# Attention scores from float32r high/low stacks: two heads in the row halves of TensorE, a causal mask added by matmul, and maxima over two PSUM banks

## The chip, the core and the metric

The kernel runs on one core of a Trainium2 chip. The metric is the time on the device in microseconds (us), the median of several executions. Each execution covers the whole layer: loading the inputs, attention, the feed-forward part and storing the output.

## What is computed

The reference is one pre-norm transformer layer on x of shape (1, 1024, 256) in float32, with 16 heads of 16 elements:

```python
xn = layernorm(x)
xq = rope((xn @ Wq.T + bq).reshape(b, s, H, D))
xk = rope((xn @ Wk.T + bk).reshape(b, s, H, D))
xv = (xn @ Wv.T + bv).reshape(b, s, H, D)
scores = einsum('bqhd,bkhd->bhqk', xq, xk) / sqrt(D)
scores = where(causal, -inf, scores)
x = x + einsum('bhqk,bkhd->bqhd', softmax(scores), xv) @ Wo.T + bo
# then: x + down_scale * (silu(h @ gate_q * gate_scale) * (h @ up_q * up_scale)) @ down_q
# with h = layernorm(x) and weights rounded to float8
```

## The kernel before

**Order of the work.** The kernel is a list of steps. `plan_steps` (L214) gives each step an engine, a planned duration, the steps that it waits for and the PSUM banks that it holds; `Plan.solve` (L102) sorts the steps of each engine greedily and deals out the 8 banks. `FAVOUR` (L28) shifts the urgency of a kind of step. Each engine then walks its own list and waits on semaphores.

**Tiles.** The 1024 positions are T = 8 tiles of 128. Tiles 0 to 3 are chunk 0, tiles 4 to 7 chunk 1. The 16 heads are 4 groups of 4. A unit u is a chunk of queries with a group of heads, so there are 8 units.

**Making the score operands.** For each tile DVE normalises x (L820 to L833), PE multiplies with the weights (`qk` L1074, `v` L1081, true float32, two instructions for a product), DVE adds the bias (L841), and POOL (with DVE for four tiles) turns by the rope angles (L662, L666, L854). DVE adds the two rope products (`rope_sum`, L864). Then comes the split of each number into three bfloat16 parts: `p1` (ACT, L742) rounds, `rest` (DVE, L871, two instructions for a tile) subtracts, `p2` (ACT, L748) rounds the rest, `p3` (POOL, L672) subtracts again. Tiles 0, 3 and 6 have copies of the first part made by DVE (`spread`, L879). The parts of q and k are laid side by side in `parts`, so that 6 blocks of 16, 96 rows in all, give the product of q and k to nearly float32 precision in one bfloat16 matmul. `turn_stack` (PE, L1093) turns 32 blocks for each tile; `stack_act` (ACT, L752) and `stack_dve` (DVE, L883) copy them from PSUM into `q_stack` and `k_stack`, 8 heads at a time.

**First pass (row maxima).** For each unit, query tile t and head, `max` (PE, L1106) writes one bank of scores of up to 512 keys, and `taken` (DVE) reduces it: L920 for a piece on the diagonal, which adds a mask from `causal_sb` and keeps the maximum in an accumulator, L925 for a piece left of it. Four pieces, in `FAR`, are taken as two heads over two banks (L1118, L935). Up to `MAX_AHEAD` = 3 pieces may stand ahead of DVE. `neg` (DVE, L943 to L949) makes the negated maximum as two bfloat16 numbers, `shift` (PE, L1124) turns it, `shift_copy` (ACT, L767) copies it, and two DMAs from SP put it into two extra rows of `q_stack`.

**Second pass.** `score` (PE, L1137) computes the transposed scores minus maximum for two heads in two banks with 98 rows. `exp` (ACT, L761) takes both. `mask` (POOL, L697) zeroes above the diagonal. `pv` (PE, L1154) multiplies with the values: four heads of 32 output columns in four column groups of the array. Then `o_copy`, `turn_o`, `norm`.

**Rest.** `project` (PE, L1176) and `resid` (DVE, L964) end attention. `bo` (POOL, L651) has by then added the output bias to `x_sb`, one instruction for each tile, placed behind `xn` of its tile. The feed-forward part is `gate` and `up` (L1194), `tanh`, `gated`, `fuse`, `fh`, `fl` and `down` (L1205), all with float32r operands on PE. POOL and DVE round the weights meanwhile (L680 to L687, L890 to L904).

The lines of `neg` and of `then_wait` read:

```python
def then_wait(ins):
    n_steps[0] += 1
    ins.then_inc(dve_step, 1)
    dve.wait_ge(dve_step, n_steps[0])
...
    then_wait(nc.vector.tensor_scalar(neg_max[:, i, :, 0, :], top, -1.0, None, ALU.mult))
    nc.vector.scalar_tensor_tensor(neg_max[:, i, :, 1, :], top, -1.0, neg_max[:, i, :, 0, :],
                                   ALU.mult, ALU.subtract).then_inc(neg_ready, 1)
```

## Time and profile before

| What | us |
|---|---|
| median of 3 executions (245.05 to 245.33) | 245.11 |
| profiled execution, from the first to the last instruction | 244.1 |
| DVE busy | 192.8 |
| PE busy (ends of matmuls are modelled) | 215.7 |
| ACT busy | 150.8 |
| POOL busy | 126.4 |

The profile is of one execution. Its own device time isn't listed, so its span of 244.1 us is set against the median: 1.0 us lies around it. Shares of busy time are averages over stages: a loading stage of some 15 us, the making of the operands, a long stretch in which both passes run together, and from some 180 us the feed-forward part with the last unit of the second pass.

### The profile page before, as it was taken

The page shows a single profiled execution, that of the slowest core. Times are in us where ns is not written, and L with a number is a line of the kernel's source. Part 1 is how long each engine was busy: PE and PEld are TensorE (multiplying, and loading weights), DVE is VectorE, ACT ScalarE, POOL GpSimd, SP SyncE. Part 2 cuts the span into 40 slices and gives each one's busy share as a digit, 9 for nine tenths or more (in the row PEclk, how much of TensorE's full clock was granted, in tenths as well). Part 3 has the DMA queues.
Part 4 walks back from the last instruction along what each step waited for, and adds up shares of the span by engine and source line. Part 5 has one row for each costly group of instructions (what it writes and reads, how often), then busy time and mean ns, then how long its engine had stood idle before and what let it go on. Part 6 is the DMA issues. An engine that isn't in the chain of part 4 may idle for free.

```text
span 244.1 us, 4568 instructions
## 1 busy us (share of the span) xinstructions
PE 215.7 (88%) x1453; PEld 114.7 (47%) x1453; DVE 192.8 (79%) x562; ACT 150.8 (62%) x225; POOL 126.4 (52%) x157
## 2 busy tenths in 40 slices
PE   6736999698999799899999999999998999999970
PEld 2313876463447235234333432442463348888870
DVE  5238979999999989999999999989984235867522
ACT  2204799759759849574777667587559875264420
POOL 3057865863764636842016655744756154364654
PEclk9997799999999989999999999999999999999997
DMA  6860000000110002000010202010000000000202
GB/s 179 214 145 0 0 4 0 3 1 2 34 37 0 1 4 65 3 0 4 0 34 4 66 0 56 3 43 21 24 23 3 0 0 5 0 0 3 86 0 86
DMA packets 10120, 7.04 MB, mean 29 GB/s; under 512 B 4242, under 2 KB 9938, under 8 KB 10098
## 3 DMA queue, kind: packets, MB, share of 16 engines
q1 hardware_dynamic: 9682, 6.43, 9.6%
q10 hardware_dynamic: 416, 0.33, 0.4%
q8 instruction: 12, 0.20, 0.4%
q14 instruction: 10, 0.08, 0.1%
HBM read 5.58 MB, written 1.05 MB: 27 GB/s over the span
## 4 chain that ended last, share of the span: by engine, by line
PE 46%; DVE 30%; issue 14%; ACT 4%; POOL 3%; POOLq 1%; DVEq 0%; ACTq 0%
PE ps L1194 9%; DVE max_junk L920 9%; PE ps L1154 9%; PE ps L1137 7%; PE ps L1106 6%; DVE maxes L925 6%; PE ps L1205 4%; PE ps L1093 3%; DVE rest L871 2%; PE ps L1176 2%; PE ps L1081 2%; PE ps L1074 2%; POOL rstd L645 1%; ACT q_stack L752 1%; DVE maxes L920 1%
## 5 line engine op out<-in xcount | busy, mean ns | idle before, releaser
L761 ACT ACTIVATE probs<-ps 128x1024 f32<-128x1024 f32 (+3 forms) x96 | 74.6, 812 | 31.2 <-PE ps L1137 23.4
L920 DVE CUSTOM_DVE_ANT_0 max_junk<-ps,causal_sb 128x128 bf16<-128x128 f32 (+3 forms) x128 | 58.8, 482 | 1.2 <-PE ps L1106 0.9
L1106 PE MATMUL ps<-k_stack,q_stack 96*128 96x512 bf16 (+3 forms) x184 | 51.9, 330 | 3.7 <-ACT k_stack L752 1.3
L1137 PE MATMUL ps<-q_stack,k_stack 98*128 98x512 bf16 (+3 forms) x192 | 46.0, 327 | 2.5 <-DVE maxes L920 1.7
L1154 PE MATMUL ps<-probs,v_ones 128*32 128x512 f32 (+3 forms) x384 | 41.4, 507 | 0.3 <-ACT probs L761 0.3
L925 DVE TENSOR_REDUCE maxes<-ps 128x1 f32<-128x512 f32 x56 | 38.4, 685 | 2.2 <-PE ps L1106 2.0
L697 POOL TENSOR_SCALAR_AFFINE_SELECT probs<-probs 128x512 f32<-128x512 f32 x32 | 20.6, 646 | 33.4 <-ACT probs L761 33.2
L1106 PEld LDWEIGHTS ps<-k_stack,q_stack 96*128 96x128 bf16 x184 | 16.3, 97 | 39.8 <-DVE maxes L920 17.7
L1137 PEld LDWEIGHTS ps<-q_stack,k_stack 98*128 98x128 bf16 x192 | 15.7, 98 | 23.3 <-issue 6.3
L705 POOL TENSOR_TENSOR fl<-fuse,fh 128x512 fp32r<-128x512 f32 x12 | 15.5, 1299 | 12.4 <-ACT fh L800 12.4
L996 DVE SCALAR_TENSOR_TENSOR gated<-tanh_sb,ps 128x512 f32<-128x512 f32 x12 | 8.2, 687 | 15.8 <-ACT tanh_sb L794 15.8
L680 POOL TENSOR_TENSOR w_raw<-w_raw,w_exp 128x384 f32<-128x384 f32 (+1 forms) x14 | 12.4, 883 | 13.0 <-DVE w_exp L896 13.0
L1093 PE MATMUL ps<-ident_bf,parts 128*96 128x128 bf16 x256 | 18.8, 230 | 0.2 <-DVE q_stack L883 0.2
L1093 PEld LDWEIGHTS ps<-ident_bf,parts 128*96 128x96 bf16 x256 | 17.3, 131 | 2.5 <-DVE q_stack L883 1.1
L1074 PE MATMUL ps<-w_t,xn_t 128*128 128x512 f32 x32 | 16.7, 654 | 1.0 <-ACT xn_t L733 0.6
L672 POOL TENSOR_TENSOR parts<-rest,parts 128x256 bf16<-128x256 f32 x16 | 11.0, 710 | 11.7 <-ACT parts L748 11.7
L666 POOL TENSOR_TENSOR qk_sin<-qk,sin_sb 128x256 f32<-128x256 f32 x16 | 15.4, 980 | 0.1
L1154 PEld LDWEIGHTS ps<-probs,v_ones 128*32 128x32 f32 x384 | 7.9, 108 | 15.7 <-issue 11.0
L752 ACT COPY k_stack<-ps 96x1024 bf16<-96x1024 bf16 x15 | 15.0, 1015 | 0.0
L800 ACT CAST fh<-fuse 128x512 fp32r<-128x512 f32 x12 | 7.4, 620 | 10.2 <-PE ps L1205 8.5
L682 POOL TENSOR_TENSOR w_raw<-w_raw,w_exp 128x384 f32<-128x384 f32 (+1 forms) x14 | 12.7, 910 | 1.1
L1205 PE MATMUL ps<-w_down,fh 128*128 128x256 f32 x48 | 12.1, 287 | 1.3 <-POOL fl L705 1.3
(97 smaller groups left out, 381.6 us busy)
## 6 DMA issues: line engine op xcount, KB each, us to landing
out_dram<-out_sb SPq DMA_DIRECT2D x4, 256.0 KB, 2.1
w_raw<-in_L_ffn_gate_w_dram SPq DMA_DIRECT2D x4, 192.0 KB, 2.4
w_raw<-in_L_ffn_up_w_dram SPq DMA_DIRECT2D x4, 192.0 KB, 2.5
w_raw<-in_L_ffn_down_w_dram SPq DMA_DIRECT2D x6, 128.0 KB, 2.1
x_sb<-in_L_attn_x_dram SPq DMA_DIRECT2D x1, 512.0 KB, 3.8
x_sb<-in_L_attn_x_dram SPq DMA_DIRECT2D x2, 128.0 KB, 3.3
w_in<-in_L_attn_Wk_dram ACTq DMA_DIRECT2D x1, 256.0 KB, 4.5
w_in<-in_L_attn_Wq_dram SPq DMA_DIRECT2D x1, 256.0 KB, 4.3
```

Of the source, the lines that this page charges most:

```text
L697: nc.gpsimd.affine_select(out=block_, in_=block_, compare_op=ALU.is_ge, fill=0.0, base=0, pattern=[[0, G], [1, P]], channel_multiplier=-1) ...
L752: nc.scalar.copy(*stack_copy(n)).then_inc(stack_act, 1)
L761: nc.scalar.activation(probs[:, k % 2, 2 * pair:2 * pair + 2, q0:C], ps[:, b0:b1 + 1:b1 - b0, q0:C], ACT.Exp, scale=SCALE).then_inc(exp_do ...
L920: nc.vector.tensor_tensor_reduce(out=max_junk[:, k % 4, 0:w], in0=ps[:, bank, 0:w], in1=causal_sb[:, C - w:C], scale=1.0, scalar=-3.0e38, ...
L925: nc.vector.reduce_max(maxes[:, u % 2, k0 // C, col:col + 1], ps[:, bank, 0:w], AX.X).then_inc(max_taken, 1)
L1074: last = nc.tensor.matmul(ps[:, bank[0], :], xn_t[:, n % 4, k, :], w_t[:, k, 0:2 * E], start=(k == 0), stop=(k == EK - 1))
L1093: last = nc.tensor.transpose(o[:, h * P:(h + 1) * P], parts[:, t % 2, 8 * b + h, :, :].rearrange("p b d -> p (b d)"), ident_bf[:, :])
L1106: nc.tensor.matmul(ps[:, bank[0], 0:w], q_stack[0:STACK, g * G + h, t * P:(t + 1) * P], k_stack[0:STACK, g * G + h, k0:k0 + w], start=True ...
L1137: last = nc.tensor.matmul(ps[:, bank[i], q0:C], k_stack[0:ROWS, h, j * P:(j + 1) * P], q_stack[0:ROWS, h, c * C + q0:(c + 1) * C], start=T ...
L1154: last = nc.tensor.matmul(ps[32 * h:32 * h + 32, o, q0:C], v_ones[:, j, g * G + h, :], probs[:, k % 2, h, q0:C], start=(j == 0), stop=(j = ...
L1194: last = nc.tensor.matmul(ps[:, bank[0], :], w[:, k, it * P:(it + 1) * P], xs[:, k, :], start=(k == 0 and a == 0), stop=(k == EK - 1 and a ...
L1205: last = nc.tensor.matmul(ps[:, o[i // 2], (i % 2) * E:(i % 2 + 1) * E], fs[:, n % 2, i * P:(i + 1) * P], w_down[:, it, :], start=(it == 0 ...
```

## The change

The score operands become float32r in two parts. `high` (ACT) rounds to float32r, `low` (POOL) or `low_dve` (DVE, tiles 0 to 3) subtracts; `rest`, `p2`, `p3` and `spread` are gone. A stack has 3 blocks of 16 rows, 48 in all, and with 2 rows for the maximum 50. Two heads share the 128 partitions: the even head stands in rows 0 to 49, the odd head in rows 64 to 113. `turn_stack` turns float32 blocks of two heads, 16 for each tile instead of 32. The ones that meet the maximum are set once in `parts` by POOL memsets, in place of a DMA of `ones_row`.

In the first pass every piece is two heads, or four where the width allows, over two banks. A piece on the diagonal begins with two bfloat16 matmuls (identity by `mask_bf`) that write the mask, and the scores are accumulated on it. One reduction without mask takes both banks. `neg` works on each of the 4 query tiles apart, and its numbers are float32r. `bo` is planned behind the last `turn_stack`, and `resid` waits for its own tile's `bo` instead of the last. `MAX_AHEAD` goes from 3 to 2; only three of the copies of stacks stay on DVE. `FAVOUR` is as it was, and has no entry for `high`, `low` and `low_dve`.

```diff
-STACKS_BY_DVE = [1, 4, 8, 15, 20, 25]
+STACKS_BY_DVE = [1, 4, 8]
-SPREAD_BY_DVE = [0, 3, 6]
+LOW_BY_DVE = [0, 1, 2, 3]
-MAX_AHEAD = 3
+MAX_AHEAD = 2
...
-        p.add(("bo", t), "gpsimd", 687.0, [("xn", t), ("bo_in", 0)])
...
+    for t in range(T):
+        p.add(("bo", t), "gpsimd", 730.0, [("turn_stack", 4 * T - 1), ("bo_in", 0)])
...
-    STACK = 6 * D
+    STACK = 3 * D
     ROWS = STACK + 2
+    HALF = P // 2
...
-        q_stack = sb("q_stack", [P, H, S], bf16)
-        k_stack = sb("k_stack", [P, H, S], bf16)
+        q_stack = sb("q_stack", [P, H // 2, S], fp32r)
+        k_stack = sb("k_stack", [P, H // 2, S], fp32r)
...
+        def low_of(n):
+
+            one_side = H * HALF - D
+            low = parts[:, n % 2, :, :, :].rearrange("p s h r -> p (s h r)")[:, 2 * D:2 * D + 2 * one_side]
+            low = low.rearrange("p (s b d) -> p s b d", s=2, d=D)[:, :, 0:(H - 1) * 4 + 1:4, :]
+            return (low, qk_rot[:, n % 2, :].rearrange("p (s h d) -> p s h d", s=2, d=D),
+                    parts[:, n % 2, :, :, 0:D].bitcast(fp32), ALU.subtract)
...
+        def half(stack, g, h, rows):
+
+            return stack[HALF * (h % 2):HALF * (h % 2) + rows, (g * G + h) // 2, :]
...
+            sp.dma_start(causal_sb[:, :], causal[:, C - P:C]).then_inc(mask_in, 16)
             load_x(2)
...
+                elif kind == "high":
                     act.wait_ge(rope_done, n + 1)
                     if n >= 2:
                         act.wait_ge(stack_turned, 4 * (n - 1))
                     for side in range(2):
+                        dst = high_blocks(n, side)
+                        last = nc.scalar.copy(dst, heads(qk_rot, n, side).unsqueeze(2).to_broadcast(dst.shape))
+                    last.then_inc(high_ready, 1)
...
+                    nc.vector.reduce_max(maxes[:, u % 2, k0 // C, col:col + 2 * ni].rearrange("p (i b) -> p b i", b=2),
+                                         ps[:, bank:bank + 2, 0:ni * w].rearrange("p b (i w) -> p b i w", i=ni),
+                                         AX.X).then_inc(max_taken, 1)
...
+                    for a in range(TC):
+                        part = top[:, a * G:(a + 1) * G].rearrange("p (i b) -> p b i", b=2)
+                        then_wait(nc.vector.tensor_scalar(neg_max[:, i, a, :, 0, :], part, -1.0, None, ALU.mult))
+                        last = nc.vector.scalar_tensor_tensor(neg_max[:, i, a, :, 1, :], part, -1.0,
+                                                              neg_max[:, i, a, :, 0, :].bitcast(fp32),
+                                                              ALU.mult, ALU.subtract)
+                    last.then_inc(neg_ready, 1)
...
+                    if diagonal:
+                        for o in bank:
+                            nc.tensor.matmul(ps[:, o, 0:ni * w].rearrange("p (i w) -> p i w", i=ni)[:, :, w - P:w],
+                                             ident_bf[:, :], mask_bf[:, 0:ni, :], start=True, stop=False,
+                                             skip_group_check=True)
+                    for i in range(ni):
+                        for a in range(2):
+                            h = 2 * (i0 + i) + a
+                            last = nc.tensor.matmul(ps[:, bank[a], i * w:(i + 1) * w],
+                                                    half(q_stack, g, h, STACK)[:, t * P:(t + 1) * P],
+                                                    half(k_stack, g, h, STACK)[:, k0:k0 + w],
+                                                    start=not diagonal, stop=True, skip_group_check=diagonal)
+                    last.then_inc(max_scored, 1)
```

**Where instructions move: POOL, from its first power for a mean square to the rope of the second tile.** Before (L645 is the power, L651 `bo`, L662 and L666 the rope, L672 `p3`):

```order
L645 TENSOR_TENSOR rstd<-var_eps,minus_half 128x1 x2
L651 TENSOR_TENSOR x_sb<-x_sb,bo_bc 128x256 x2
L645 TENSOR_TENSOR rstd<-var_eps,minus_half 128x1
L666 TENSOR_TENSOR qk_sin<-qk,sin_sb 128x256 x2
L662 TENSOR_TENSOR qk_cos<-qk,cos_sb 128x512
L666 TENSOR_TENSOR qk_sin<-qk,sin_sb 128x256 x2
L651 TENSOR_TENSOR x_sb<-x_sb,bo_bc 128x256
L672 TENSOR_TENSOR parts<-rest,parts 128x16x16 x2
```

With the change (L630 is the power, L647 and L651 the rope):

```order
L622 MEMSET parts 128x2x16x2
L624 MEMSET parts 128x64x14
L630 TENSOR_TENSOR rstd<-var_eps,minus_half 128x1 x3
L651 TENSOR_TENSOR qk_sin<-qk,sin_sb 128x256 x2
L647 TENSOR_TENSOR qk_cos<-qk,cos_sb 128x512
L651 TENSOR_TENSOR qk_sin<-qk,sin_sb 128x256 x4
```

The two additions of the output bias no longer stand between the second and the third power, and the ropes of three tiles follow with nothing between them but each other.

**PE, from the last transpose before the first maxima.** Before (L1093 `turn_stack`, L1106 `max`, L1081 `v`, L1067 `turn_xn`, L1060 `turn_w`):

```order
L1093 MATMUL ps<-ident_bf,parts 96x128 x56
L1106 MATMUL ps<-k_stack,q_stack 128x128 x3
L1081 MATMUL ps<-w_t,xn_t 128x256 x2
L1067 MATMUL ps<-ident_sb,xn 128x128 x2
L1106 MATMUL ps<-k_stack,q_stack 128x128
L1060 MATMUL ps<-ident_sb,w_in 128x128 x4
L1106 MATMUL ps<-k_stack,q_stack 128x256 x2
```

With the change (L1042 `turn_stack`, L1025 `qk`, L1059 the mask, L1065 `max` in row halves):

```order
L1042 MATMUL ps<-ident_sb,parts 128x128 x12
L1025 MATMUL ps<-w_t,xn_t 128x512 x2
L1059 MATMUL ps<-mask_bf,ident_bf 128x256 x2
L1065 MATMUL ps<-k_stack,q_stack 128x128 x4
L1042 MATMUL ps<-ident_sb,parts 128x128 x4
L1059 MATMUL ps<-mask_bf,ident_bf 128x2x128 x2
L1065 MATMUL ps<-k_stack,q_stack 128x256 x4
```

Before, all of these use the full array. Now PE goes from full-array instructions to instructions in row halves and back around every piece on the diagonal. Over the whole program the kinds full array, row halves and column groups follow each other 244 times, where full array and column groups changed 92 times before.

## Rows read from the trace of the kernel before

**Rows 1.** The page, part 1: busy time, share of the span, instructions.
```profile
PE 215.7 (88%) x1453; PEld 114.7 (47%) x1453; DVE 192.8 (79%) x562; ACT 150.8 (62%) x225; POOL 126.4 (52%) x157
```
**Rows 2.** By stretch: us, busy PE, PEld, DVE, ACT, POOL (instructions), PEclk, DMA, GB/s.
```profile
90.00:180.00 90.00, 86.57 (x619) 34.16 (x620) 86.39 (x252) 61.15 (x87) 46.26 (x59) 1.00 0.08 22
180.00:233.00 53.00, 52.27 (x314) 36.07 (x313) 30.50 (x74) 31.23 (x50) 25.13 (x28) 1.00 0.04 14
```
**Rows 3.** Who waited for whom, PE for DVE: total us, times, longest.
```profile
PEld ps L1106 <- DVE maxes L920: 17.7, 35, 1.7
PEld ps L1106 <- DVE maxes L925: 10.8, 21, 0.8
```
**Rows 4.** DVE in order of time, 102.5 to 105 us: start, length, instruction.
```profile
102.54 1.21 DVE L935 TENSOR_REDUCE maxes<-ps 128x2 f32<-128x1024 f32 x1
103.68 0.67 DVE L925 TENSOR_REDUCE maxes<-ps 128x1 f32<-128x512 f32 x1
104.28 0.68 DVE L920 CUSTOM_DVE_ANT_0 max_junk<-ps,causal_sb 128x512 bf16<-128x512 f32 x1
```
**Rows 5.** Groups of instructions by shape: xcount | busy us, mean ns | idle before.
```profile
L871 DVE TENSOR_TENSOR rest<-qk_rot,parts 128x256 f32<-128x256 f32 x16 | 8.8, 587 | 0.9 <-ACT parts L742 0.8
L879 DVE COPY parts<-parts 128x512 bf16<-128x512 bf16 x6 | 2.6, 478 | 0.0
L883 DVE COPY q_stack<-ps 96x1024 bf16<-96x1024 bf16 x5 | 3.4, 677 | 0.0
L748 ACT CAST parts<-rest 128x512 bf16<-128x512 f32 x16 | 9.1, 617 | 5.8 <-DVE rest L871 5.6
L1106 PE MATMUL ps<-k_stack,q_stack 96*128 96x128 bf16 x32 | 6.3, 223 | 0.7 <-DVE maxes L920 0.6
```
**Rows 6.** DVE, the two instructions of `neg`, 127.7 to 129.2 us.
```profile
127.96 1.00 DVE L948 TENSOR_SCALAR neg_max<-max_all 128x16 bf16<-128x16 f32 x1
128.99 0.17 DVE L949 SCALAR_TENSOR_TENSOR neg_max<-max_all,neg_max 128x16 bf16<-128x16 f32 x1
129.10 0.69 DVE L925 TENSOR_REDUCE maxes<-ps 128x1 f32<-128x512 f32 x1
```
**Rows 7.** The same, all of `neg` in chunk 1, by shape.
```profile
L949 DVE SCALAR_TENSOR_TENSOR neg_max<-max_all,neg_max 128x16 bf16<-128x16 f32 x4 | 2.2, 540 | 0.1
L948 DVE TENSOR_SCALAR neg_max<-max_all 128x16 bf16<-128x16 f32 x4 | 1.9, 476 | 0.1
```
**Rows 8.** The chain that ended last: start, length, what.
```profile
34.01 3.32 PE ps L1093 x56
39.60 1.80 PE ps L1074 x4
107.33 0.44 PE ps L1160 x4
142.79 1.00 PE ps L1154 x8
221.32 1.92 PE ps L1205 x16
223.24 3.73 PE ps L1194 x16
```
**Rows 9.** The same chain, 134 to 142 us.
```profile
137.17 0.43 PE ps L1137 x2
137.61 0.36 PE ps L1154 x8
```
**Rows 10.** The start in order of time, POOL, DVE and PE.
```profile
12.42 0.69 DVE L841 TENSOR_TENSOR qk<-ps,bias_bc 128x512 f32<-128x512 f32 x1 [0.20 <-PE ps L1074]
15.01 1.40 POOL L651 TENSOR_TENSOR x_sb<-x_sb,bo_bc 128x256 f32<-128x256 f32 x2 [7.54 <-DMA bo_bc<-in_L_attn_bo_dram]
16.88 1.68 POOL L666 TENSOR_TENSOR qk_sin<-qk,sin_sb 128x256 f32<-128x256 f32 x2
25.91 3.36 PE L1093 MATMUL ps<-ident_bf,parts 128*96 128x128 bf16 x32
```

More of the change, by code:

```diff
@@ L193, in __init__ @@
         self.pieces = [[] for _ in units]
-        self.far = [[] for _ in units]
         for u, (c, g) in enumerate(units):
             for t in range(TC * c, TC * c + TC):
-                self.far[u] += [(t, pair) for pair in range(G // 2) if c and (u, t, pair) in FAR]
-                for h in range(G):
-                    for k0 in range(0, (t + 1) * P, C):
-                        w = min(C, (t + 1) * P - k0)
-                        if k0 or (t, h // 2) not in self.far[u]:
-                            self.pieces[u].append((h, t, k0, w, k0 + w == (t + 1) * P))
+                for k0 in range(0, c * C, C):
+                    self.pieces[u] += [(t, i, 1, k0, C, False) for i in range(G // 2)]
+                w = (t + 1) * P - c * C
+                ni = G // 2 if w * (G // 2) <= C else 1
+                self.pieces[u] += [(t, i, ni, c * C, w, True) for i in range(0, G // 2, ni)]
         self.exps = [[(j, pair, max(0, (j - TC * c) * P)) for j in range(TC * (c + 1)) for pair in range(2)]
@@ L208, in __init__ @@
         self.first_piece = [sum(len(p) for p in self.pieces[:u]) for u in n]
-        self.first_far = [sum(len(f) for f in self.far[:u]) for u in n]
         self.first_exp = [sum(len(e) for e in self.exps[:u]) for u in n]
@@ L668, in _ @@
                     last.then_inc(rope_mul, 1)
-                elif kind == "p3":
-                    pool.wait_ge(p2_ready, n + 1)
-                    for side in range(2):
-                        last = nc.gpsimd.tensor_tensor(blocks(n, side, P3_BLOCKS), one(rest, n, side),
-                                                       blocks(n, side, P2_FIRST), ALU.subtract)
-                    last.then_inc(p3_ready, 1)
+                elif kind == "low":
+                    pool.wait_ge(high_ready, n + 1)
+                    nc.gpsimd.tensor_tensor(*low_of(n)).then_inc(low_ready, 1)
                 elif kind == "round":
@@ L723, in _ @@
                 kind, n = step[:2]
+                if step == ("high", 0):
+                    act.wait_ge(mask_in, 16)
+                    nc.scalar.copy(mask_bf[:, :, :], causal_sb[:, :].unsqueeze(1).to_broadcast([P, 2, P])).then_inc(mask_set, 1)
                 if kind == "w_copy":
@@ L740, in _ @@
                     for side in range(2):
-                        dst = blocks(n, side, P1_FIRST if n in SPREAD_BY_DVE else P1_BLOCKS)
-                        last = nc.scalar.copy(dst, spread(one(qk_rot, n, side), dst))
-                    last.then_inc(p1_ready, 1)
-                elif kind == "p2":
-                    act.wait_ge(rest_ready, n + 1)
-                    for side in range(2):
-                        dst = blocks(n, side, P2_BLOCKS)
-                        last = nc.scalar.copy(dst, spread(one(rest, n, side), dst))
-                    last.then_inc(p2_ready, 1)
+                        dst = high_blocks(n, side)
+                        last = nc.scalar.copy(dst, heads(qk_rot, n, side).unsqueeze(2).to_broadcast(dst.shape))
+                    last.then_inc(high_ready, 1)
                 elif kind == "stack_act":
```

215 lines of the change are left out of this document (70 added, 145 removed).

## The prediction

> **What bounds the kernel now.** I read the totals first. No engine is full over the whole span; DVE is busy for 192.8 us of 244.1 and ACT for 150.8 [rows 1]. Then the stretches: between 90 and 180 us DVE is busy for 86.4 of 90 us, and PE for 86.6, but between 180 and 233 us PE is busy for 52.3 of 53 and DVE for 30.5 only [rows 2]. The reader should see two stages with two bounds. In the first, PE looks as busy as DVE, yet the table of waits says that PE's weight loads for the first pass waited 17.7 and 10.8 us for DVE to empty a bank [rows 3]. So DVE sets the pace there, and PE has some 28.5 us of slack. In the second stage PE sets it. The start is a third: POOL stands for 7.54 us until the output bias lands, adds it twice, and only then begins the rope of tile 0 at 16.88 us, though its input was ready at 12.42 + 0.69 = 13.1 us [rows 10].
>
> **The change part by part, on DVE.** *Maxima.* A reduction over 1024 elements is followed by the next after 1.14 us, one over 512 after 0.60 us [rows 4]. So 512 more elements cost 0.54 us, and the fixed part of an instruction is about 0.07 us; the masked form has the same pace. Both versions reduce 73,728 elements per partition. Before, 128 + 56 + 4 = 188 instructions do it, now 80. The saving is 108 x 0.07 = 7.6 us, far less than the halved count suggests. The mask's addition rode free in the old instruction, so leaving it out saves nothing more. *The split.* `rest` goes (8.8 us), `spread` goes (2.6 us), three stack copies go (3 x 0.68 = 2.0 us) [rows 5]; four `low_dve` of 512 elements come, at the 0.69 us of the bias addition of that size [rows 10], 2.8 us. *The negated maxima.* This is the part that costs. Two instructions become eight for a unit. The second of a pair lasts 0.17 us and the next instruction starts after 0.11 us; the first, which is waited for, takes about 0.17 + 0.03 us when nothing holds it [rows 6]. A pair is 0.31 us, four pairs 1.24, so 0.93 us more for each of 8 units, 7.5 us. But the first of a pair lasted 1.00 us in one case [rows 6], and the means in chunk 1 are 476 and 540 ns [rows 7], so 0.68 us of a pair is holding. If that grows with the count, chunk 1 adds 4 x 3 x 0.68 = 8 us. I take 12, between 7.5 and 15.5. DVE in all: -7.6 - 8.8 - 2.6 - 2.0 + 2.8 + 12 = **-6 us**, all of it in the stage that DVE bounds.
>
> **On PE.** There are 96 pairs of matmuls of 512 columns and 32 each of 384, 256 and 128. A bfloat16 pair of 512 takes 0.43 us [rows 9]; the smaller ones by columns 0.32, 0.22 and 0.11, 21 us for all 96. A float32r matmul of 512 columns takes 3.73 / 16 = 0.233 us and one of 256 takes 1.92 / 16 = 0.12 us [rows 8]. No row shows two row halves at once, so I bound it. Serial, a pair of 512 is 0.466 us. Wholly side by side it is 0.233 us. The nearest row is `pv`: eight float32 instructions of 512 columns in 1.00 us [rows 8], where one alone takes 1.80 / 4 = 0.45 us [rows 8]; its four column groups run wholly together. I take the overlapped end, but with two weight loads at 0.12 us each as a floor: 0.25 us for 512 columns and 0.24 for every smaller pair. That is 96 x 0.18 = -17.3 and 23 - 21 = +2 us. The masks stream 16,384 columns; at the 3.32 / 56 = 0.059 us of a bfloat16 transpose of 128 columns [rows 8] that is +7.5 us. *Changes between full array, row halves and column groups* are new, 152 more than before. The price of one comes from `pv`: 1.00 us for 512 columns [rows 8] and 0.36 us for 128 [rows 9] leave 0.14 us at no columns, for the way in and out, so 0.07 us each and +11 us. The transposes go from 256 x 0.059 to 128 x 0.11 us [rows 8], -1 us, and those of the maxima add 32 x 0.05 = 1.6 us. PE in all: **+4 us**, against 28.5 us of slack, so I cost it at nothing in the first stage. Were that slack gone, it would show in full. In the last stage 10 pairs of 512 save 1.8 us, 6 smaller ones and a dozen changes of mode give about that back: 0.
>
> The Trainium skill, in "TensorE: Matmul & The Clock Gate", section "Measured speedup vs the span model", gives 3.07x for four row tiles. Estimated from that page, two tiles would run at 77% of the ideal, a pair of 512 would take 0.30 us instead of 0.25, and PE would come to +9 instead of +4 us. No row of this trace shows row tiles; the nearest one, of column groups, shows no such loss.
>
> **On ACT and POOL.** ACT exchanges its casts of three parts for two copies of 512 elements per tile, and its stack copies get half as wide. It only gains, and was not the bound in either stage; the cover is DVE's stream and I count nothing. POOL loses `p3` for eight tiles and gains `low` for four, and `bo` moves to where it has room. Three memsets of `parts` stand ahead of POOL's first power in place of one of `ones_row`. The largest has 896 elements; the first transpose of x also waits for weights, so I count nothing, at most 1 us.
>
> **The start.** Without `bo` the rope of tile 0 may begin at 13.1 instead of 16.88 us, 3.7 us earlier. Then the chain gets shorter: rope 1.68, sum 0.69, `high` 2 x 0.62 [rows 5], `low_dve` 0.69, with hand-overs about 18.3 us for the first stack transpose, where it was 25.91 [rows 10]. That is 7.6 us for the first tile. The next tiles are paced by POOL's rope and DVE, and keep part of it. Bounds 3.7 and 8; I take **-6 us**.
>
> **Hand-overs.** A piece now needs two neighbouring banks, and so does a pair of scores; with `pv` and the transposes eight banks are short, and only two pieces stand ahead. DVE then waits for PE more often. Between 0 and +10 us (80 pieces at 0.12 us); I take **+3 us**, near zero, as PE fills a pair in 0.25 us while DVE needs 1.14.
>
> Sum: -6 - 6 + 3 = -9 us. The profiled execution would go from 244.1 to 235 us, and with the 1.0 us around it the median from 245.1 to **236 us**.
>
> **The rivals.** *B, everything is gained.* `neg` costs only 7.5 us, the start gives 8, hand-overs 0. DVE -10.7, start -8: 226 us. For it: PE has slack, ACT loses load. Against: rows 7 show that DVE's small instructions do get held.
>
> *C, `neg` eats the gain.* If 16 of the 32 waited instructions last the 1.00 us of rows 6 instead of 0.17, that is +13 on the 7.5, DVE comes to +2 and with start and hand-overs 244 us: next to no change. Against it: the 476 ns mean says that fewer than half are held so long.
>
> *D, the row halves run one after the other.* Then the pairs of 512 cost 96 x 0.036 = +3.5, the smaller 32 x (0.36 + 0.24 + 0.24) = 27 instead of 21, +6, and with masks, changes and transposes (+19) PE comes to +28, as much as its slack. From there on PE is the bound in the first stage, DVE's gain is worth nothing and hand-overs count in full: 245.1 - 6 + 0 + 10 = 249 us, slower. [...] Against: the column groups.
>
> *E, each change of mode empties the array.* A first-pass matmul of 128 columns lasts 0.223 us [rows 5], of which 0.053 us is streaming; the other 0.17 us at each of 152 changes is 26 instead of 11 us. PE comes to +19 and 9 us of slack are left, hand-overs rise to 8: 241 us. The rows of `pv` speak for 0.07. The Trainium skill has this rule in "TensorEngine Tiling (Array Packing)", section "Key Properties": a change of tiling mode drains the TensorE.
>
> That the change doesn't do what it says I exclude: the order shows the new instructions.
>
> **How the numbers follow.** My forecast gets 0.45 (its own range 230 to 241 us), B 0.15, C 0.12, D 0.18, E 0.10. The predicted time is that of the forecast. A range of 226 to 249 us holds the forecast, E and C, and about half of B and of D. A measurement of this kernel can tell 0.2% from no change, 0.5 us. Faster: 0.45 + 0.10 + 0.15 and a third of C, 0.74. Slower: D and a third of C, 0.22. The same: 0.04.
>
> **What would show it.** In the profile of the changed kernel: the first stack transpose near 18 us (start right); 0.25 us from pair to pair of 512 columns on PE (0.47 would be D); the reductions of two banks 1.14 us apart; `neg` at some 3 us for a unit of chunk 1 (over 4 would be C); DVE still over 90% busy between 60 and 170 us. If instead PE's loads no longer wait for DVE and DVE waits for PE by more than 10 us, the step on hand-overs or on PE was wrong. PE's clock is taken as it is; where it falls to its lower level of 1.2 GHz for long, all terms on PE are wrong.

## The result, and the profile after

The changed kernel takes **260.9 us** (median of 4 executions, 259.4 to 263.4) beside 245.2 us before (245.1 to 245.5): a ratio of 1.061, interval 1.057 to 1.065. The forecast was 236.0 us in a range up to 249. The profiled execution is that of 263.4 us, with a span of 261.6 us. The executions differ more than those of before, and with the granted clock: spans of 257.7, 259.2 and 261.6 us at mean clocks of 0.963, 0.955 and 0.936. From here on a time is the median of those executions that lie within 1.5% of the kernel's shortest; the longer ones showed a lower granted clock.

The page's totals, busy time and clock in 40 slices (against rows 1):

```profile
PE 229.8 (88%) x1421; PEld 127.3 (49%) x1421; DVE 184.1 (70%) x353; ACT 133.8 (51%) x213; POOL 120.7 (46%) x147
...
PEclk9977999999997799979995899999999999997998
```

The two stretches of [rows 2]: length, busy PE, PEld, DVE, ACT, POOL, then clock:

```profile
90.00:180.00 90.00, 83.42 (x582) 38.80 (x580) 75.49 (x142) 52.94 (x78) 48.13 (x64) 0.92 0.07 19
180.00:233.00 53.00, 49.12 (x318) 27.39 (x318) 24.85 (x57) 31.37 (x48) 17.02 (x20) 1.00 0.03 11
```

The table of waits, where [rows 3] had PE's loads waiting for DVE for 17.7 and 10.8 us:

```profile
ACT probs L740 <- PE ps L1085: 44.3, 48, 4.2
...
DVE maxes L882 <- PE ps L1065: 14.8, 19, 2.5
...
PEld ps L1059 <- DVE maxes L882: 9.9, 15, 2.1
```

DVE has 8.7 us less work in all, where the sum had 6. Yet the stage that was said to be DVE's is slower: DVE is busy for 75.5 of 90 us where it was for 86.4, and now it waits for PE. The clock column of that stage went from 1.00 to 0.92. ACT's wait for scores rose as well, from 23.4 to 44.3 us. The reader should see that work left DVE and the time didn't follow.

The start in order of time (against rows 10), POOL, DVE and PE:

```profile
13.36 1.69 POOL L651 TENSOR_TENSOR qk_sin<-qk,sin_sb 128x256 f32<-128x256 f32 x2
...
16.12 0.67 DVE L843 TENSOR_TENSOR qk_rot<-qk_cos,qk_sin 128x512 f32<-128x512 f32 x1
18.68 0.68 DVE L847 TENSOR_TENSOR parts<-qk_rot,parts 128x512 fp32r<-128x512 f32 x1
...
20.64 1.06 PE L1032 MATMUL ps<-w_t,xn_t 128*128 128x256 f32 x2
21.50 2.88 PE L1042 MATMUL ps<-ident_sb,parts 128*128 128x128 f32 x16
```

The rope begins at 13.36 us and not at 16.88, the first stack transpose at 21.5 and not at 25.9. Its input was ready at 19.4 (18.68 + 0.68), but matmuls of `v` stood before it. The lead holds through chunk 0: `neg` of units 0 to 3 begins its last instruction at 47.5, 58.3, 69.3 and 82.6 us, before at 51.3, 61.3, 76.2 and 88.7. Chunk 1 loses it and more: 110.9, 135.0, 164.8 and 190.0 against 109.4, 129.0, 151.9 and 176.0. So 20 us are lost from unit 3 to unit 7, all in chunk 1; the 14 us by which unit 7 is late become 17.5 at the end of the span.

`neg` of unit 5 on DVE (against rows 6), with the reduction before and after it:

```profile
131.33 1.22 DVE L882 TENSOR_REDUCE maxes<-ps 128x2 f32<-128x1024 f32 x1
...
132.86 0.72 DVE L897 TENSOR_SCALAR neg_max<-max_all 128x4 fp32r<-128x4 f32 x1
133.62 0.17 DVE L898 SCALAR_TENSOR_TENSOR neg_max<-max_all,neg_max 128x4 fp32r<-128x4 f32 x1
133.70 0.71 DVE L897 TENSOR_SCALAR neg_max<-max_all 128x4 fp32r<-128x4 f32 x1
134.44 0.16 DVE L898 SCALAR_TENSOR_TENSOR neg_max<-max_all,neg_max 128x4 fp32r<-128x4 f32 x1
134.52 0.16 DVE L897 TENSOR_SCALAR neg_max<-max_all 128x4 fp32r<-128x4 f32 x1
...
135.07 1.22 DVE L882 TENSOR_REDUCE maxes<-ps 128x2 f32<-128x1024 f32 x1
```

Eight steps take 2.21 us, two of them held at 0.7 us. The reduction of two banks lets the next instruction start after 1.13 us, at 132.46, as forecast.

PE beside it and earlier, in row halves (L1065, L1085) and full array (L1124, L1059):

```profile
93.65 0.50 PE L1085 MATMUL ps<-q_stack,k_stack 50*128 50x512 f32 x2
93.99 0.40 PE L1065 MATMUL ps<-k_stack,q_stack 48*128 48x512 f32 x2
94.22 0.39 PE L1085 MATMUL ps<-q_stack,k_stack 50*128 50x512 f32 x2
...
127.55 0.50 PE L1065 MATMUL ps<-k_stack,q_stack 48*128 48x512 f32 x2
127.89 0.40 PE L1085 MATMUL ps<-q_stack,k_stack 50*128 50x512 f32 x2
128.22 1.13 PE L1124 MATMUL ps<-wo_t,attn_t 128*128 128x256 f32 x4
129.19 0.28 PE L1059 MATMUL ps<-mask_bf,ident_bf 128*128 128x128 bf16 x2
129.39 0.50 PE L1065 MATMUL ps<-k_stack,q_stack 48*128 48x512 f32 x2
129.82 0.28 PE L1059 MATMUL ps<-mask_bf,ident_bf 128*128 128x128 bf16 x2
```

A pair of 512 columns that comes first in row halves takes 0.34 us to the next pair (93.65 to 93.99, 127.55 to 127.89); one that follows another pair takes 0.23 (93.99 to 94.22). To an instruction in the full array it takes 0.33 to 0.43 us (127.89 to 128.22, 129.39 to 129.82), and 0.43 is what a bfloat16 pair took before [rows 9]. The forecast had 0.25.

### The profile page after: what moved, and what is told of

Read it like the earlier page. It is cut to its first block, busy times and chain, and to the rows that moved or that the text cites. A ratio compares the mean times of both kernels' runs of the same rounds, so it can differ in the third digit from the quotient of the medians.

```text
span 261.6 us, 4245 instructions
## 1 busy us (share of the span) xinstructions
PE 229.8 (88%) x1421; PEld 127.3 (49%) x1421; DVE 184.1 (70%) x353; ACT 133.8 (51%) x213; POOL 120.7 (46%) x147
## 4 chain that ended last, share of the span: by engine, by line
PE 54%; DVE 25%; issue 10%; ACT 4%; SPq 3%; POOL 2%; DMA 1%; POOLq 0%; DVEq 0%; ACTq 0%
DVE maxes L882 10%; PE ps L1102 10%; PE ps L1142 10%; PE ps L1085 7%; PE ps L1065 6%; PE ps L1042 4%; PE ps L1153 4%; PE ps L1025 3%; PE ps L1032 3%; DVE neg_max L898 3%; DVE neg_max L897 3%; ACT probs L740 2%; PE ps L1059 2%; PE ps L1073 2%; PE ps L1124 2%
## 5 line engine op out<-in xcount | busy, mean ns | idle before, releaser
L740 ACT ACTIVATE probs<-ps 128x1024 f32<-128x1024 f32 (+3 forms) x96 | 75.8, 812 | 47.8 <-PE ps L1085 44.3
L882 DVE TENSOR_REDUCE maxes<-ps 128x2 f32<-128x1024 f32 (+2 forms) x80 | 87.0, 1108 | 15.2 <-PE ps L1065 14.8
L1085 PE MATMUL ps<-q_stack,k_stack 50*128 50x512 f32 (+3 forms) x192 | 38.0, 412 | 2.0 <-ACT probs L740 1.8
L1065 PE MATMUL ps<-k_stack,q_stack 48*128 48x512 f32 (+3 forms) x192 | 38.6, 429 | 0.8 <-ACT probs L740 0.4
L1085 PEld LDWEIGHTS ps<-q_stack,k_stack 50*128 50x128 f32 x192 | 18.4, 192 | 27.1 <-issue 15.0
L1065 PEld LDWEIGHTS ps<-k_stack,q_stack 48*128 48x128 f32 x192 | 17.8, 195 | 15.4 <-issue 7.1
L1059 PE MATMUL ps<-mask_bf,ident_bf 128*128 128x128 bf16 (+1 forms) x96 | 15.5, 243 | 5.3 <-DVE maxes L882 4.4
L1042 PE MATMUL ps<-ident_sb,parts 128*128 128x128 f32 x128 | 19.6, 295 | 0.0
L651 POOL TENSOR_TENSOR qk_sin<-qk,sin_sb 128x256 f32<-128x256 f32 x16 | 15.6, 1002 | 8.5 <-DVE qk L820 8.4
L662 POOL TENSOR_TENSOR w_raw<-w_raw,w_exp 128x384 f32<-128x384 f32 (+1 forms) x14 | 12.8, 915 | 14.0 <-DVE w_exp L863 14.0
L1042 PEld LDWEIGHTS ps<-ident_sb,parts 128*128 128x128 f32 x128 | 15.5, 152 | 4.7 <-issue 3.4
L1025 PE MATMUL ps<-w_t,xn_t 128*128 128x512 f32 x32 | 16.0, 630 | 1.6 <-ACT xn_t L718 1.3
L1059 PEld LDWEIGHTS ps<-mask_bf,ident_bf 128*128 128x128 bf16 x96 | 6.8, 97 | 18.7 <-DVE maxes L882 9.9
L957 DVE SCALAR_TENSOR_TENSOR fuse<-gated,half_gu,ps 128x512 f32<-128x512 f32 x12 | 9.0, 746 | 8.0 <-PE ps L1142 4.0
L727 ACT CAST parts<-qk_rot 128x512 fp32r<-128x512 f32 x16 | 9.1, 620 | 7.6 <-DVE qk_rot L843 6.7
```

Of the source, the lines that this page charges most:

```text
L651: last = nc.gpsimd.tensor_tensor(o[:, :, :, a], v[:, :, :, 1 - a], s[:, :, a].unsqueeze(1).to_broadcast([P, 2 * H, D // 2]), ALU.mult)
L740: nc.scalar.activation(probs[:, k % 2, 2 * pair:2 * pair + 2, q0:C], ps[:, b0:b1 + 1:b1 - b0, q0:C], ACT.Exp, scale=SCALE).then_inc(exp_do ...
L882: nc.vector.reduce_max(maxes[:, u % 2, k0 // C, col:col + 2 * ni].rearrange("p (i b) -> p b i", b=2), ps[:, bank:bank + 2, 0:ni * w].rearr ...
L1025: last = nc.tensor.matmul(ps[:, bank[0], :], xn_t[:, n % 4, k, :], w_t[:, k, 0:2 * E], start=(k == 0), stop=(k == EK - 1))
L1042: last = nc.tensor.transpose(ps[:, bank[0], h * P:(h + 1) * P], parts[:, t % 2, b // 2, 2 * i:2 * i + 2, :].rearrange("p h r -> p (h r)"). ...
L1059: nc.tensor.matmul(ps[:, o, 0:ni * w].rearrange("p (i w) -> p i w", i=ni)[:, :, w - P:w], ident_bf[:, :], mask_bf[:, 0:ni, :], start=True, ...
```

## The experiments

Theories after the result: *N*, `neg`'s small steps; *K*, pieces of two banks and their hand-overs (called rival B in the first three expectations below); *S* (first written *P*, PE's work grew), PE's row halves with their changes of mode and the clock; *O*, the order of the work was made for other durations. Each time stands beside runs of the kernel before on the same chip (245.2 to 245.7 us).

**Masks and the price of a mode (a_nomask, m_pe, a_onehalf).** a_nomask drops the mask matmuls (the two under `if diagonal`) and leaves the order:

```diff
-                    if diagonal:
+                    if False:
...
-                                                     start=not diagonal, stop=True, skip_group_check=diagonal)
+                                                     start=True, stop=True)
```

The causal mask of the maxima is left out in it.

> The changed kernel, same plan and order, without the 96 mask matmuls of the first pass (its maxima then also take scores above the diagonal). Theory P: the masks' streams (7 us) and some 90 changes of mode go, 247 to 252 us. Rival B (banks and hand-overs): PE's load does not matter, 258 us or more.

Measured 260.2 us, ratio 1.060 (1.053 to 1.066): no change against the changed kernel, though 96 matmuls and the changes of mode around them go. The clock may hide a part: three of its four executions had a mean of 0.937, which is 9 us more at 1.2 GHz than the changed kernel's 0.955, and by the estimate given further down that is worth 3 to 4 us. More than that the masks did not cost in this order.

m_pe (one execution) holds PE's matmuls alone, in rows of one kind; it computes nothing of the layer.

> TensorE alone: long rows of independent matmuls, nothing of the layer is computed (x is copied out). Theory P (PE's work grew): two float32r matmuls of 512 columns in the two row halves take some 0.34 us together, as in the changed kernel's trace, less than the 0.43 us of two bfloat16 ones but far from 0.233; pairs of 128 columns take more than the 0.11 us of bfloat16, at least 0.24; a full-array matmul of 128 columns between pairs costs its 0.06 us and 0.1 us or more for the two changes of mode. Rival B (PE's work did not grow, the banks and hand-overs did): 0.25 us for a pair of 512, and an insertion costs 0.06 us alone. Rival D (no overlap): 0.47 us for a pair.

Its timeline on PE; L430 are pairs in row halves and L440 pairs in the full array, each with one full-array matmul of 128 columns between them:

```profile
58.03 0.50 PE L430 MATMUL ps<-a 50*128 50x512 f32 x2
58.46 0.23 PE L426 MATMUL ps<-a 128*128 128x128 bf16 x1
58.62 0.51 PE L430 MATMUL ps<-a 50*128 50x512 f32 x2
59.06 0.23 PE L426 MATMUL ps<-a 128*128 128x128 bf16 x1
...
74.53 0.23 PE L436 MATMUL ps<-a 128*128 128x128 bf16 x1
74.57 0.70 PE L440 MATMUL ps<-a 128*128 128x512 f32 x2
75.11 0.23 PE L436 MATMUL ps<-a 128*128 128x128 bf16 x1
```

The round takes 0.60 us (58.46 to 59.06) with row halves and 0.58 us (74.53 to 75.11) without. In a stream a pair side by side takes 0.228 us (m_clock, below) and the small matmul 0.059 [rows 8], so 0.31 us of the round are something else; of the full-array round, 2 x 0.23 + 0.059 us, it is 0.06. The two changes of mode cost between 0.25 and 0.31 us, 0.13 to 0.16 us each and not 0.07. In such rounds they eat all that the halves gain. Rival E had the size nearly right (0.17). The Trainium skill says in "TensorEngine Tiling (Array Packing)", section "Key Properties", that a change of the tiling mode drains the TensorE; the trace agrees, with these 0.13 to 0.16 us.

a_onehalf lets both heads of a pair read the first row half, so that PE does them one after the other; the odd heads' own scores are left out in it.

```diff
-            return stack[HALF * (h % 2):HALF * (h % 2) + rows, (g * G + h) // 2, :]
+            return stack[0:rows, (g * G + h) // 2, :]
```

> The changed kernel, same plan and order, but both heads of a pair are read from the first row half, so that nothing runs side by side (the odd heads' results are those of the even ones). Theory P: a pair of 512 goes from 0.34 to 0.47 us, 144 pairs' worth of columns, +15 to +20 us, 275 to 281 us. Rival B: most of it hides, under 266 us. Rival D: unchanged, 261 us.

Measured 313.0 us in the shortest execution, at a mean clock of 0.84, and 332.9 to 334.5 us at 0.78 to 0.79 in the other three: far above every expectation. The expectations counted columns at 2.4 GHz. Here the clock itself fell, for 97 us of the shortest execution by its mean. That asked for a measurement of its own, m_clock below.

**The place of the output bias (b_bo).**

```diff
-        p.add(("bo", t), "gpsimd", 687.0, [("xn", t), ("bo_in", 0)])
...
+    for t in range(T):
+        p.add(("bo", t), "gpsimd", 730.0, [("turn_stack", 4 * T - 1), ("bo_in", 0)])
```

> The kernel before with the addition of the output bias alone moved behind the last stack transpose, and resid waiting for its own tile's. If the start's gain is real and lasts, 241 to 243 us; if DVE takes it back, 245 us.

Measured 245.1 us, ratio 1.0005 (0.998 to 1.003). The first rope sum comes at 15.8 us instead of 19.6 and `neg` of unit 3 ends 4.6 us earlier, but `neg` of unit 7 at 177.1 instead of 176.0. The gain is real and is worth nothing at the end.

**Two corners: first pass and stacks apart (b_first_new, a_first_old).** b_first_new puts the change's first pass on before's bfloat16 stacks; a_first_old puts before's on the change's:

```diff
-                for h in range(G):
-                    for k0 in range(0, (t + 1) * P, C):
...
+                for k0 in range(0, c * C, C):
+                    self.pieces[u] += [(t, i, 1, k0, C, False) for i in range(G // 2)]
+                w = (t + 1) * P - c * C
+                ni = G // 2 if w * (G // 2) <= C else 1
+                self.pieces[u] += [(t, i, ni, c * C, w, True) for i in range(0, G // 2, ni)]
```

> Before's bfloat16 stacks, splits and neg, with the first pass of the change: pieces of two heads (four where they fit) over two banks, the mask by matmul in the full array, one reduction without mask, at most two pieces ahead, no FAR list. The output bias stays where it was. What it tells: how much of the 15.7 us comes from the two-bank pieces alone. Theory K (two-bank pieces hold banks and hand over late in chunk 1): slower than before by 8 us or more, 253 us or over, with the first pass of units 4 to 7 ending later by 10 us or more and DVE waiting for the first-pass matmuls by more than 10 us. Theory S (the float32r stacks in row halves are what costs, by changes of mode, exposed weight loads and the clock): 239 to 248 us, near before, since DVE saves some 7 us of fixed parts. Theory N (the small steps of neg on DVE): 238 to 246 us.

> The other corner: the changed kernel's float32r stacks in row halves, its splits, its eight-instruction neg and its place of the output bias, with the first pass of before: one bank and one head for a piece, the mask added by DVE in the masked reduction, at most three pieces ahead (no FAR list). Theory K: most of the loss comes back, 245 to 251 us, and DVE waits for the first pass by less than 8 us. Theory S: it stays slow, 257 us or more, since all row-half matmuls and their changes of mode are still there; PE's clock shows its lower level of 1.2 GHz for 30 us or more. Theory N: 258 to 262 us.

b_first_new: 252.95 us, ratio 1.028 (1.022 to 1.034), at K's bound of 253, but with `neg` of unit 7 only 6.4 us late and DVE waiting 5.8 us for the first pass, where K wanted over 10 of each. a_first_old: 262.1 us (260.2 and 264.1), ratio 1.068 (1.058 to 1.078), so the old first pass brings nothing back. S's sign came too: mean clocks of 0.931 and 0.905 are 36 and 50 us at 1.2 GHz. Its pieces are matmuls in one row half each. K alone can't be the cause, and the two corners don't add up (7.3 and 16.5 us for a change of 15.7): what one part costs hangs on the rest, which points to the order.

**`neg` in two steps, more ahead (a_neg2, a_ahead3).** a_neg2 stores the maxima so that one instruction covers all four tiles; a_ahead3 changes MAX_AHEAD from 2 to 3.

```diff
-                    for a in range(TC):
-                        part = top[:, a * G:(a + 1) * G].rearrange("p (i b) -> p b i", b=2)
-                        then_wait(nc.vector.tensor_scalar(neg_max[:, i, a, :, 0, :], part, -1.0, None, ALU.mult))
...
+                    part = top.rearrange("p (t i) -> p t i", i=2)
+                    of = [neg_max[:, i, :, :, a, :].rearrange("p t b i -> p (t b) i") for a in range(2)]
+                    then_wait(nc.vector.tensor_scalar(of[0], part, -1.0, None, ALU.mult))
```

> The changed kernel with neg as two instructions for a unit again: the maxima are stored pair by pair and not head by head, so that the two parts are each one (or one of each half) instruction over all four query tiles. Theory N: 248 to 254 us, since DVE loses some 10 us of small steps and of holding in the stage where it sets the pace. Theories K and S: 257 to 261 us, because DVE is only 84% busy there and waits for PE.

> The changed kernel with one number changed: at most three pieces ahead of DVE instead of two, so up to six banks for the first pass. Theory K, if the loss is DVE waiting for a piece that PE could have made earlier: 252 to 257 us and DVE's wait for the first pass falls from 14.8 us to under 8. If the banks themselves are short: 261 to 268 us, since the second pass then waits for banks. Theories S and N: 258 to 262 us, no change.

a_neg2: 251.6 us, ratio 1.020 (1.012 to 1.028), N's value: 9.3 us come back, though K and S expected none. a_ahead3: 258.5 us, ratio 1.052 (1.048 to 1.057), some 2 us less and DVE's wait for the first pass at 17.0 us, not under 8: K's mechanism falls.

**`neg` alone in the kernel before (b_neg8).**

```diff
-                    then_wait(nc.vector.tensor_scalar(neg_max[:, i, :, 0, :], top, -1.0, None, ALU.mult))
...
+                    for a in range(TC):
+                        then_wait(nc.vector.tensor_scalar(neg_max[:, i, a, 0, :], top[:, a, :], -1.0, None, ALU.mult))
+                        last = nc.vector.scalar_tensor_tensor(neg_max[:, i, a, 1, :], top[:, a, :], -1.0,
+                                                              neg_max[:, i, a, 0, :], ALU.mult, ALU.subtract)
```

> The kernel before with one part of the change alone: neg as eight instructions for a unit (each of the four query tiles apart) instead of two; all else is as before. So far undoing that part in the changed kernel (a_neg2) brought back some 10 us. Theory N, the small steps cost DVE that time wherever they stand, since DVE sets the pace in both kernels: 252 to 256 us. If they only hurt together with the rest of the change (fuller PE, pieces of two banks): 245 to 250 us.

254.9 us, ratio 1.038 (1.033 to 1.044): 9.7 us for 48 small instructions. DVE in b_neg8 from 132.4 us, and PE from 133.6 us:

```profile
132.45 1.00 DVE L949 TENSOR_SCALAR neg_max<-max_all 128x4 bf16<-128x4 f32 x1
133.48 0.16 DVE L950 SCALAR_TENSOR_TENSOR neg_max<-max_all,neg_max 128x4 bf16<-128x4 f32 x1
133.56 0.97 DVE L949 TENSOR_SCALAR neg_max<-max_all 128x4 bf16<-128x4 f32 x1
134.57 0.54 DVE L950 SCALAR_TENSOR_TENSOR neg_max<-max_all,neg_max 128x4 bf16<-128x4 f32 x1
...
133.61 0.50 PE L1139 MATMUL ps<-q_stack,k_stack 98*128 98x384 bf16 x2
136.57 0.71 PE L1108 MATMUL ps<-k_stack,q_stack 96*128 96x128 bf16 x2 [2.46 <-DVE maxes L920]
```

The three steps that are held last 1.00, 0.97 and 0.54 us. Meanwhile no bank is emptied, PE comes to its next piece and stands for 2.46 us, and as it walks its list in order, scores and `pv` stand behind it.

**The order (a_order, a_neg2_order, b_first_order, then b_order, b_bo_order, a_neg2_order2).** These keep a kernel's instructions and change what sets their order: FAVOUR and PATIENCE, and the list of stack copies on DVE, which moves a few copies between ACT and DVE. A search over the plan picked each. Of a_order:

```diff
-        p.add(("neg", u), "vector", 520.0, [("taken", u, len(pieces[u]) - 1), at("shift", u - 2)])
+        p.add(("neg", u), "vector", 2400.0, [("taken", u, len(pieces[u]) - 1), at("shift", u - 2)])
...
-STACKS_BY_DVE = [1, 4, 8]
+STACKS_BY_DVE = [1, 2, 4, 5, 6, 10, 21]
```

> All instructions of the changed kernel, neg in eight steps included, but in another order: the planner counts neg at 2400 ns instead of 520, and FAVOUR, PATIENCE and the list of stack copies on DVE were searched anew for it (FAVOUR now has entries for high, low and low_dve). Theory O, the order was made for the old durations and much of the loss is PE and DVE meeting in the wrong order: 246 to 252 us. If the loss is work and hand-overs that no order takes away: 257 us or more.

> The changed kernel with neg in two instructions (as a_neg2, 251.6 us) and an order searched anew for it in the same way. Theory O: 240 to 245 us, below the kernel before. If the order is not what is left: 249 to 252 us.

> b_first_new (before's bfloat16 stacks, first pass in pieces of two banks with the mask by matmul, 252.95 us) with an order searched anew for it. Theory O: 244 to 248 us, so that two-bank pieces cost nothing by themselves. If two-bank pieces cost in any order, through banks and hand-overs: 250 us or more.

> The control for the searched orders: all instructions of the kernel before, with an order searched anew in the same way as for a_order (FAVOUR, PATIENCE, and nine stack copies on DVE instead of six). If a search gives time to any kernel: 236 to 241 us. If the old order was already made for these durations and only the changed kernels lacked one (theory O): 243 to 248 us.

> b_bo (the kernel before with only the output bias moved, 245.14 us) with an order searched anew for it. If the 4 us that the rope of tile 0 starts earlier reach the end once the order fits: 240 to 243 us. If the start is not on what sets the end, because PE and DVE are full from 90 us on whatever comes first: 244 to 247 us.

> The changed kernel with neg in two instructions once more, with another searched order (other FAVOUR, ten stack copies on DVE). The first one ran from 244.34 to 251.60 us. If the spread is the clock's (10 us at 1.2 GHz in the fastest run, 31 us in the slowest): again a spread of 3 us or more, lowest 243 to 246 us, and its length follows the time at the lower level by some 0.35 us for each us. If the first order was a bad one: under 243 us with a spread below 2 us.

| Instructions of | old order | searched order | ratio of the searched one to before |
|---|---|---|---|
| before | 245.3 | 240.9 | 0.982 (0.978 to 0.985) |
| before, `bo` moved | 245.1 | 241.2 | 0.986 (0.979 to 0.993) |
| before, new first pass | 253.0 | 245.6 | 1.000 (0.997 to 1.003) |
| change, `neg` in two | 251.6 | 245.8; second order 240.5 | second: 0.981 (0.978 to 0.983) |
| the change | 260.9 | 248.0 | 1.012 (1.007 to 1.016) |

O holds for the change (12.9 us come back) and for the two-bank pieces (7.3 us). The control went against O's narrow form: before gains 4.4 us too, so its order was not the best for it either. Beside b_order, then, the two-bank pieces are still 4.7 us behind, about as much as two searched orders can differ, and whether they cost something by themselves is not shown. a_neg2_order narrowly missed its 240 to 245 us (244.3 and 247.2, at mean clocks of 0.979 and 0.966). The second order shows next to no spread (240.3 to 240.8), as was expected if the first was a bad one, and is 5.3 us faster; at nearly the same clock the two are 4.5 us apart (spans of 242.6 us at 0.979 and 238.1 at 0.982). An order found this way is good or bad by some 5 us.

**The price of `neg` in the best orders (a_order2, b_order_neg8).** They keep the orders of a_neg2_order2 and of b_order on every engine, with `neg` in eight steps.

> The whole change, neg in eight steps included, in the order of a_neg2_order2 (240.48 us with two steps), word for word the same order on every engine. It gives the price of neg in the best order found, and with b_order (240.91 us) the worth of the whole change when each kernel has a searched order. If neg costs the same in any order (9.7 us in before's, 9.3 in the change's): 249 to 251 us. If a better order leaves room for it: 242 to 246 us.

> b_order (before's instructions in a searched order, 240.91 us) with neg alone in eight steps, the same order on every engine. If neg costs the same in any order: 249 to 252 us. If a better order leaves room for it: 242 to 246 us.

249.4 us, ratio 1.015 (1.007 to 1.023), and 249.0 us, ratio 1.016 (1.010 to 1.021). So `neg` costs 9.7 and 8.1 us in before's two orders, 9.3 and 8.9 us in the change's two. The clock's share is small in the 8.1 us: b_order's mean clocks were 0.970 to 0.983, those with `neg` in eight steps 0.967 to 0.975.

**Which matmuls bring the clock down (m_clock).** PE alone, always busy, 512 columns each, one execution; no layer is computed.

> PE alone, always busy, matmuls of 512 columns in sections of some 11 us, with full-array float32r between every two kinds: pairs in row halves with 50 rows (float32r), one half alone with 50 rows, pairs with 64 rows, bfloat16 with 96 rows in the full array, float32r with 96 rows, bfloat16 pairs with 50 rows. If the kind of matmul brings the clock down (theory S on the clock): the granted clock goes to 1.2 GHz in or just behind the sections in row halves, longest for one half alone, and stays at 2.4 GHz in the full-array sections that do not follow one. If the falls come by chance or by time alone: they stand in any section. A pair in row halves takes 0.22 to 0.30 us at 2.4 GHz.

Stretches: length, busy PE, PEld, DVE, POOL, then the granted clock as a share of 2.4 GHz:

```profile
31.00:41.00 10.00, 10.00 (x90) 8.22 (x90) 0.00 (x0) 0.00 (x0) 1.00 0.00 0
42.00:52.00 10.00, 10.00 (x46) 8.24 (x45) 0.00 (x0) 0.00 (x0) 1.00 0.01 2
53.00:57.00 4.00, 4.00 (x19) 3.18 (x19) 0.00 (x0) 0.00 (x0) 1.00 0.00 0
58.00:68.00 10.00, 10.00 (x25) 7.71 (x24) 0.00 (x0) 0.00 (x0) 0.50 0.00 0
70.00:74.00 4.00, 4.00 (x11) 3.13 (x10) 0.00 (x0) 0.00 (x0) 0.50 0.00 0
76.00:82.00 6.00, 6.00 (x28) 4.95 (x27) 0.00 (x0) 0.00 (x0) 1.00 0.00 0
```

31 to 41 us are float32r pairs in row halves: 0.228 us for a pair from the first to the last of 96 matmuls (10.82 us for 47.5 pairs), at 2.4 GHz. From 42 us stands the full array, 0.23 us each. From 52.7 us one row half works alone, and the clock is at 1.2 GHz from some 57.6 us until 74.7, 5 us into the full-array section that follows. No other section lowers it, pairs of 50 rows and of 64 rows and bfloat16 pairs included. m_pe shows the same a second time: its clock falls at 39.9 us, in its own section of one half alone, and comes back at 46.8 us among unbroken pairs. So row halves in an unbroken stream of pairs run wholly side by side and keep the clock; one half alone does not. That fits a_onehalf's 313 us and more and the long stretches at 1.2 GHz of a_first_old, whose first pass uses one half at a time.

In m_pe the clock also fell in the L430 rounds, where a pair and a small full-array matmul take turns (same columns):

```profile
58.00:63.50 5.50, 5.50 (x30) 2.66 (x29) 0.00 (x0) 0.00 (x0) 1.00 0.00 0
64.00:69.50 5.50, 5.50 (x19) 2.25 (x19) 0.00 (x0) 0.00 (x0) 0.50 0.01 3
...
74.80:80.00 5.20, 5.20 (x28) 2.83 (x28) 0.00 (x0) 0.00 (x0) 1.00 0.00 0
```

PE shows as busy throughout. So pairs that are broken by changes of mode can bring it down as well, in this one execution, while the same rounds in the full array (74.8 to 80 us) ran at 2.4 GHz.

## Why the prediction was wrong

**The start, -6 us.** The mechanism was right, the size smaller (first transpose 4.4 us earlier, not 7.6), and its worth was wrong: 0 us, in the old order (b_bo) and in a searched one (b_bo_order 241.2, b_order 240.9).

**DVE, -6 us.** The pieces held. Reductions follow after 1.13 us and DVE's total fell by 8.7 us. `neg`, forecast at 12 between 7.5 and 15.5, went from 5.8 to 17.2 us of DVE's time, +11.4, and costs the kernel 8.1 to 9.7 us. Its holding too (0.7 us, two of four in one unit) is what rows 6 and 7 said. Nothing there was mis-sized enough to matter; that the sum of it reaches the end of the kernel is what failed.

**The step that failed: "PE in all +4 us, against 28.5 us of slack, so I cost it at nothing", and with it that DVE's work counts in full.** The 28.5 us are waits of weight loads. These two rows of the kernel before (grouped by line: busy us, mean ns, idle before, releasers) stand for the same instructions:

```profile
L1106 PE MATMUL ps<-k_stack,q_stack 96*128 96x512 bf16 (+3 forms) x184 | 51.9, 330 | 3.7 <-ACT k_stack L752 1.3 <-DVE maxes L925 0.8 <-DVE maxes L920 0.8
...
L1106 PEld LDWEIGHTS ps<-k_stack,q_stack 96*128 96x128 bf16 x184 | 16.3, 97 | 39.8 <-DVE maxes L920 17.7 <-DVE maxes L925 10.8 <-issue 3.3
```

The load stood for 28.5 us, the array before the same matmuls for 1.6 us on account of DVE. The row of the stretch said the same: PE busy for 86.6 of 90 us [rows 2], set aside for the table of waits. The Trainium skill says it in "TensorE: Matmul & The Clock Gate", section "Architectural detail: the array is 16× 32×32, not 1× 128×128": the queue can pull a weight load ahead of matmuls in flight. The trace agrees, 39.8 us of waiting by the loads against 3.7 by the array. So PE was as full as DVE in chunk 1, and neither a saving on DVE nor one at the start could be had alone. The best orders show it. Page part 1 and 90 to 180 us, first b_order:

```profile
PE 215.1 (90%) x1453; PEld 115.1 (48%) x1453; DVE 193.4 (81%) x565; ACT 147.1 (61%) x222; POOL 125.1 (52%) x157
...
90.00:180.00 90.00, 88.62 (x633) 34.93 (x631) 84.87 (x253) 64.51 (x90) 46.49 (x59) 1.00 0.08 22
```

and a_neg2_order2:

```profile
PE 216.3 (91%) x1421; PEld 121.0 (51%) x1421; DVE 181.9 (76%) x312; ACT 129.9 (55%) x206; POOL 120.5 (51%) x147
...
90.00:180.00 90.00, 88.18 (x658) 40.48 (x658) 78.05 (x134) 62.51 (x90) 52.90 (x70) 1.00 0.07 22
```

DVE does 11.5 us less and ACT 17 us less, PE the same within 1.2 us, and the times are 240.9 and 240.5 us. PE's own +4 us was not the error: its total grew by 1.2 us. That PE sets the pace here is read from these rows, where it is busy for over 88 of 90 us in both, and so is argued and not shown: no run changed PE's work alone in a searched order, and a_nomask, which did so in the old one, gained nothing clear.

**PE's terms.** Row halves run side by side as I took it (0.228 us a pair in a stream). In the kernel most pairs of 512 take 0.33 to 0.43 us, as most stand next to a change of mode, and a change costs 0.13 to 0.16 us and not 0.07. So the price of a change was too low by half. That PE's total came out near the forecast all the same is in part luck, as the +11 us of the changes was too small; and the masks' +7.5 us shows in no time of a_nomask.

**Hand-overs, +3 us.** DVE does wait 14.8 us for the first pass, the sign named in advance for this step being wrong. But two-bank pieces alone don't make it: b_first_new has them and waits 5.8 us, and a third piece ahead brings 2 us while the wait grows to 17.0. With a searched order they are level with the kernel before as it was (b_first_order) and 4.7 us behind b_order, so a small price of their own stays possible.

**What no term of the sum held: the order.** The planner took `neg` for 520 ns, where it lasts over 2 us, and FAVOUR had been set for other steps. With searched orders the change stands at 248.0 and 249.4 us (a_order, a_order2) and before at 240.9 us (b_order): +7.1 to +8.5 us, which is `neg` (8.9) and about nothing else. Of the 15.7 us measured, then, some 9 are `neg`, and the other 7 or so are an order that fits the change worse than it fitted before. As two orders found alike differ by some 5 us, this second number is a rough one.

**The clock** has a part in both. The changed kernel's 259.2 us at 0.955 hold 23 us at 1.2 GHz, the kernel before's 243.6 us at 0.972 hold 14. The changed kernel's spans of 257.7 us (19 us at 1.2 GHz) and 259.2 us (23 us), and a_neg2_order's of 242.6 (10 us) and 245.4 (17 us), give about 0.4 us for each such us. By this estimate 3 to 4 of the 15.7 us come by way of the clock. The prediction had taken the clock as it was.

**The rivals.** None of them was it. D's time was the nearest. Its cause, halves one after the other, did not occur; its consequence, PE as the bound and DVE's gain worth nothing, is what the rows show. E had the price of a mode nearly right, but it too counted against 28.5 us of slack. C named `neg` as the danger; its price was in my own sum.

What stays open: why some of `neg`'s waited steps are held for 0.7 to 1.0 us and others not, and which places in an order make the clock fall in the kernel; the two kinds of matmul above are shown alone, and b_neg8 without any row halves has such stretches too (mean clock 0.948 to 0.965).

## What to carry to other kernels

Before work is called hidden in PE's slack, read how long the array itself stood before those matmuls, not how long their weight loads waited; the two differed by 28.5 to 1.6 us here. A chain of small waited instructions on the engine that empties PSUM banks was paid nearly in full here, about 1.1 us for six more of them in each unit, as PE, which works in order, stands behind it. And where a table orders the work, compare two kernels with an order found for each, and try more than one: the same instructions, but for a few copies moved between ACT and DVE, ran in 245.8 and 240.5 us. Of all kernels here a_neg2_order2 (240.5 us) and b_order (240.9 us) are the fastest and cannot be told apart.

## What the runs showed of the hardware

- One row half alone (in m_clock and m_pe), and pairs that take turns with small full-array matmuls (in m_pe), brought TensorE's clock from 2.4 to 1.2 GHz although PE showed as busy throughout; unbroken pairs in both halves ran for 10.8 us at 2.4 GHz (m_clock).
- Two row halves with 512 float32r columns each take 0.228 us together in a stream, as long as one full-array matmul (0.23 us) (m_clock).
- A change between row halves and full array costs 0.13 to 0.16 us (m_pe), where the rows of `pv` [rows 8, 9] gave 0.07 us for column groups.
